# A feed-forward between two attentions: maxima scores between gate and up products, and the third gate on VectorE

## The chip, the cores and the metric

The kernel runs on one Trainium2 chip, on all 8 cores. Each core takes 2 of the 16 batches, and no core waits for another. The time is that of the slowest core, in device microseconds (us).

## The reference

Two layers follow each other on x of 16 x 512 x 128. Each adds an attention and a feed-forward to x, both taken from the same layer norm of x.

```python
xn = _layernorm(x, axis=-1)
x = x + _L0_attn_ref(xn, Q, K, V, W) + _L0_ffn_ref(xn, w_gate, w_up, w_down)
xn = _layernorm(x, axis=-1)
x = x + _L1_attn_ref(xn, Wq, Wv, Wo, bo) + _L1_ffn_ref(xn, router_w, w_gate, w_up, w_down)

# _L0_ffn_ref
gate = jnp.einsum('bsd,hd->bsh', x, wg)      # HIDDEN = 384
up = jnp.einsum('bsd,hd->bsh', x, wu)
h = jax.nn.silu(gate) * up
return jnp.einsum('bsh,dh->bsd', h, wd)
```

The first attention is causal with 16 heads of 64. The second has 16 heads of 8, with rotated queries, keys that depend on the position alone, and a softmax over all 512 positions. The second feed-forward mixes 8 experts by a router.

## The kernel before, in words

Every engine runs an order written out by hand in `program`, and semaphores tie the orders together. A core works through the first attention (`at0`) in 16 units of one batch and two heads, with the first feed-forward of batch 0 beside it. What is left of layer 0 when the last unit ends is its last output and the feed-forward of batch 1 (`ffn`). Both are done while the second attention (`at1`) starts with batch 0. This stretch between the attentions, some 12 us long, is where the change lies.

The hidden width of 384 is three tiles (`NHID` = 3), k = 0, 1, 2. For each of them:

- TensorE forms the gate product and then the up product (`tensor_gate_up`, L1137). Each is three matmuls of 128x512, since the operands are split into high and low halves in fp16.
- ScalarE takes the gate (`scalar_tanh`): L1179 writes tanh(gate / 2) to `act_gate`, L1180 writes gate / 2 to `product`.
- GpSimd forms the gated value (`gpsimd_gate`): L1185 adds 1 to `act_gate`, L1187 multiplies it by `product`. Both work in SBUF.
- VectorE multiplies by the up product, which lies in PSUM (`vector_multiply`, L1211), into `product`.
- GpSimd splits it for the down projection: L1197 (`hidden_hi`) and L1204 (`hidden_lo`). The down projection (`tensor_down`, L1148) waits for the third `hidden_lo`.

Between these stands the start of the second attention. TensorE scores for the maxima (`max_scores`, L1663), one 128x512 matmul each, into two banks in turn, so that score n waits for reduction n - 2. VectorE reduces each to a column of `at_neg_max` (`maxima`, L1899). Behind the 5th (n = 4), the 9th, and so on it packs the maxima of a head: a cast to fp16 (L1914) and a subtraction (L1916), each of 4 elements a partition, in SBUF. A packed head is turned on TensorE (L1631) and taken by ScalarE ahead of that head's scores.

The last unit of the first attention runs among it too: TensorE's weighing of the values (L873), ScalarE's yT_hi (L971), VectorE's yT_lo (`y_low`, L1055), the output projection (L886), and VectorE's addition to x (L1063).

An engine's queue is strict: an instruction that waits holds up all behind it on its engine.

Of the kernel before, what the change touches and what calls it, by code (L numbers as in the profile page):

```python
# [21 lines left out]
ALU = mybir.AluOpType  # L22
# [3 lines left out]
P = 128  # L26
CORES = 8
ALL_BATCH, SEQ, D = 16, 512, 128
# [8 lines left out]
NHID = HID // P  # L37
# [21 lines left out]
HALVES = ((0, 0), (0, 1), (1, 0))  # L59
# [29 lines left out]
def wait(eng, sem, value):  # L89

    if value > 0:
        eng.wait_ge(sem, value)
# [78 lines left out]
def program(nc, c):  # L171

    w, norm0, at0, ffn, at1, experts, beside = (
        c.weights, c.norm0, c.attention0, c.ffn0, c.attention1, c.experts, c.beside)
    expert_units = range(BATCH * E)

    x_added = at1.nth("after", "out")
    with nc.Block() as block:
        @block.sync
        def _(sp):  # L180

            w.load_first(sp)
            for u in range(UNITS):
                at0.move(sp, u)
                w.load_later(sp, u)
            experts.store(sp)

        @block.tensor
        def _(pe):
            pe.wait_ge(w.ident_ready, 5)  # L190
            warm_up(nc, c, pe, WARM_UP[0])
            norm0.first_turn(pe)
            warm_up(nc, c, pe, WARM_UP[1])
            at0.tensor_first(pe)
            at0.tensor_units(pe)

            at0.tensor_turn_last(pe)
            at0.project_out(pe, at0.last - 1)  # L200
            pe.wait_ge(at0.exp_done, 3 * 2 * UNITS)
            ffn.tensor_gate_up(pe, 0, 0)

            w.wait_constants(pe)
            pe.wait_ge(at0.pT_copied, 3 * 2 * UNITS)
            at1.tensor_maxima(pe, 0, 2)
            ffn.tensor_gate_up(pe, 0, 1)
            at1.tensor_maxima(pe, 2, 4)

            pe.wait_ge(ffn.gate_taken, 1)  # L210
            ffn.tensor_gate_up(pe, 0, 2)
            at1.tensor_maxima(pe, 4, 6)
            at0.weigh_values(pe, at0.last)
            at1.tensor_maxima(pe, 6, at1.AHEAD)
            at1.tensor(pe)


            experts.tensor_gate_up(pe, 0, 0)
            at1.turn_sums(pe, "after", at1.LAST - 1)
            at1.tensor_last_values(pe)  # L220
            experts.tensor_gate_up(pe, 0, 1)
            at1.turn_sums(pe, "after", at1.LAST)
            for u in expert_units:
                if u > 0:
                    for k in range(NFH):
                        experts.tensor_gate_up(pe, u, k)
                        if u == 1 and k == 0:
                            at1.turn_mixed(pe, "after")
                    if u == 1:
                        at1.project_out(pe, "after")  # L230
                    experts.tensor_down(pe, u - 1)
            experts.tensor_down_last(pe, expert_units[-1])

        @block.scalar
        def _(act):
            w.load_quarter(act, 0)
            w.high_half(act)
            norm0.first_high(act)
            at0.scalar_first(act)
            at0.scalar_units(act)  # L240

            at0.copy_values(act, at0.last)
            beside.scalar(act, UNITS - 1, 1)
            at0.scalar_turn_last(act)
            ffn.scalar_tanh(act, 0, 0)
            ffn.scalar_tanh(act, 0, 1)
            ffn.scalar_tanh(act, 0, 2)
            at0.y_high(act, at0.last)
            at1.scalar(act)

            at1.copy_y(act, at1.LAST - 1)
            experts.scalar_silu(act, 0, 0)
            at1.copy_y(act, at1.LAST)
            experts.scalar_silu(act, 0, 1)
            for u in expert_units:
                if u > 0:
                    for k in range(NFH):
                        experts.scalar_silu(act, u, k)
                        if u == 1 and k == 0:
                            at1.scalar_last_out(act)  # L260
                for k in range(NFH):
                    experts.scalar_high(act, u, k)

        @block.vector
        def _(dve):
            norm0.statistics(dve, 0, w.x_landed, 16)
            norm0.normalise(dve, 0)
            w.low_half(dve)
            norm0.first_low(dve)
            at0.vector_first(dve)  # L270
            at0.vector_units(dve)

            at0.add(dve, at0.last - 1)
            at1.vector_maxima(dve, range(0, 4))
            ffn.vector_multiply(dve, 0, 0)
            at1.vector_maxima(dve, range(4, 6))
            ffn.vector_multiply(dve, 0, 1)
            ffn.vector_multiply(dve, 0, 2)
            at0.y_low(dve, at0.last)
            at1.vector_maxima(dve, range(6, at1.AHEAD))  # L280
            at1.vector(dve)

            at1.take_sums(dve, "after", at1.LAST - 1)
            experts.vector_multiply(dve, 0, 0)
            at1.take_sums(dve, "after", at1.LAST)
            experts.vector_multiply(dve, 0, 1)
            for u in expert_units:
                if u > 0:
                    for k in range(NFH):
                        experts.vector_multiply(dve, u, k)  # L290
                    if u == expert_units[-1]:
                        for k in range(NFH):
                            experts.low(dve, u, k)
                    if u == 1:
                        at1.add(dve, "after", BATCH - 1)
                    experts.vector_mix(dve, u - 1, at1.spare_emptied, x_added)
            experts.vector_mix(dve, BATCH * E - 1, at1.spare_emptied, x_added)

        @block.gpsimd
        def _(pool):  # L300
            w.constants(pool)
            at1.clear(pool)
            pool.wait_ge(norm0.lo_done, 1)
            w.split(pool, 0, 2)
            for g in range(2 * UNITS):
                if g < 2 * UNITS - 1:
                    at0.normalise(pool, g)
                gpsimd_behind(pool, c, g)
            for k in range(NHID):
                ffn.gpsimd_gate(pool, 0, k)  # L310
            for k in range(NHID):
                ffn.gpsimd_high(pool, 0, k)
                ffn.low(pool, 0, k)
            at1.gpsimd(pool)

            for u in expert_units[:-1]:
                for k in range(NFH):
                    experts.low(pool, u, k)
# [789 lines left out]
class Gated:  # L1108
# [6 lines left out]
    def __init__(self, nc, c, ctx, name, n_experts, weights, down, n_hid, gate, up, out, last_out=(),  # L1115
# [8 lines left out]
        self.gate_ready, self.up_ready, self.gated_done, self.product_done, self.hi_done, self.lo_done = map(  # L1124
            sem, ("gate_ready", "up_ready", "gated_done", "product_done", "hi_done", "lo_done"))
        self.out_ready, self.added, self.stored = map(sem, ("out_ready", "added", "stored"))
        self.gate_taken, self.curve_raised = map(sem, ("gate_taken", "curve_raised"))

    def tensor_gate_up(self, pe, u, k):
        c, b, e = self.c, self.first_batch + u // self.n_experts, u % self.n_experts  # L1130
        x = [c.xT[n][:, b * SEQ:(b + 1) * SEQ] for n in range(2)]
        for m, (bank, ready, emptied) in enumerate(((self.gate[k], self.gate_ready, self.gated_done),
                                                    (self.up[k], self.up_ready, self.product_done))):

            wait(pe, emptied, self.n_hid * (u - 1) + k + 1)
            for n, (w, a) in enumerate(HALVES):
                mm = pe.matmul(bank, self.weights[w][:, e, m, k * P:(k + 1) * P], x[a], start=n == 0, stop=n == 2)  # L1137
            mm.then_inc(ready, 1)

    def tensor_down(self, pe, u, tiles=range(NB)):  # L1140
        e, j, out = u % self.n_experts, u % 2, self.out[u % len(self.out)]
# [40 lines left out]
    def gpsimd_gate(self, pool, u, k):  # L1182
# [3 lines left out]
        pool.wait_ge(self.curve_raised, self.n_hid * u + k + 1)  # L1186
        pool.tensor_tensor(curve, half_gate, curve, ALU.mult).then_inc(self.gated_done, 1)  # L1187

    def scalar_high(self, act, u, k):
        act.wait_ge(self.product_done, self.n_hid * u + k + 1)  # L1190

        wait(act, self.out_ready, u - 1)
        act.activation(self.c.hidden[u % 2][k][0][:, :], self.c.product[k][:, :], ACT.Copy).then_inc(self.hi_done, 1)  # L1193
# [9 lines left out]
        eng.wait_ge(self.hi_done, self.n_hid * u + k + 1)  # L1203
        eng.tensor_tensor(lo[:, :], self.c.product[k][:, :], hi[:, :], ALU.subtract).then_inc(self.lo_done, 1)  # L1204

    def vector_multiply(self, dve, u, k):
        dve.wait_ge(self.gated_done, self.n_hid * u + k + 1)
        dve.wait_ge(self.up_ready, self.n_hid * u + k + 1)

        wait(dve, self.lo_done, self.n_hid * (u - 1) + k + 1)  # L1210
        dve.tensor_tensor(self.c.product[k][:, :], self.c.act_gate[k][:, :], self.up[k], ALU.mult  # L1211
                          ).then_inc(self.product_done, 1)
# [890 lines left out]
```

## Time and profile before

| what | value |
|---|---|
| median of 3 runs | 386.43 us (385.88 to 386.69) |
| the profiled execution, its own time | 386.24 us |
| its span on the slowest core (core 4) | 384.2 us; the cores 382.4 to 384.2 |
| busy: TensorE, VectorE, ScalarE, GpSimd | 360.0, 263.3, 280.7, 207.1 us |
| 185.10 to 190.40 us: TensorE, VectorE, ScalarE, GpSimd busy | 5.30, 3.80, 3.43, 3.06 of 5.30 |
| 190.40 to 193.70 us | 3.15, 3.08, 0.99, 3.13 of 3.30 |
| 193.70 to 198.50 us | 2.35, 4.77, 2.32, 4.63 of 4.80 |
| mean granted TensorE clock | 0.996 to 1.000 of full speed |

Times within the span count from its start, on core 4. The three stretches of the table are that of the feed-forward's products on TensorE, that of the last weigh_values, and that up to the score of 198.53. In a timeline an instruction of 512 elements on VectorE lasts some 0.68 us, while the next one starts 0.60 us behind it; the ends overlap.

### The profile page before, as it was taken

Reading aid. Unit: us, or ns where it says so; the run is one execution under the profiler, and the core shown is the slowest. Engines: PE = TensorE matmul, PEld = TensorE weight load, DVE = VectorE, ACT = ScalarE, POOL = GpSimd, SP = SyncE. Lnnn points to the kernel's source line nnn. Section 1 sums busy time; section 2 is a strip of 40 time slices with the busy share of each in tenths; the row PEclk is TensorE's granted clock in tenths of the full one; section 3 lists DMA queues with packets and bytes.
Section 4 is the critical chain, followed back from the end, with each engine's and each line's share of the span. In section 5 each row is a group of like instructions: output and inputs, shape, how many; then the busy total and the mean of one; then the engine's idle time right before and its main releaser. Section 6 shows DMA issues by size and latency. Waiting matters only on the chain.

```text
span 384.2 us, 8433 instructions; the slowest of 8 cores (382.4 to 384.2 us)
## 1 busy us (share of the span) xinstructions
PE 360.0 (94%) x2908; PEld 206.4 (54%) x2908; DVE 263.3 (69%) x736; ACT 280.7 (73%) x638; POOL 207.1 (54%) x316
## 2 busy tenths in 40 slices
PE   7978999999999999998977999999999899999995
PEld 7445666656667666665544343333334236666663
DVE  3786666766665865666598978878887415666666
ACT  1578999999897999998645766876785766555562
POOL 5588878888898686786460546020000004656551
PEclk9999999999999999999999999999999999999999
DMA  4745554556343443330000000000000000001000
GB/s 81 256 97 139 140 131 114 121 113 132 95 105 91 103 92 84 82 83 4 0 2 2 0 2 0 3 0 2 1 0 3 0 2 2 1 2 30 0 2 27
DMA packets 15257, 20.56 MB, mean 54 GB/s; under 512 B 2800, under 2 KB 9200, under 8 KB 15216
## 3 DMA queue, kind: packets, MB, share of 16 engines
q1 hardware_dynamic: 15072, 19.78, 21.7%
q10 hardware_dynamic: 144, 0.26, 0.5%
q8 instruction: 23, 0.38, 0.4%
q14 instruction: 18, 0.15, 0.2%
HBM read 7.71 MB, written 0.52 MB: 21 GB/s over the span
## 4 chain that ended last, share of the span: by engine, by line
PE 65%; DVE 19%; ACT 6%; issue 4%; DMA 3%; POOL 2%; SPq 1%; DVEq 0%; ACTq 0%
PE psum L1137 11%; PE psum L873 7%; PE psum L1689 6%; DVE at_neg_max L1899 6%; PE psum L842 6%; PE psum L1148 5%; PE psum L1663 5%; PE psum L861 5%; PE psum L808 5%; PE psum L1676 4%; DVE psum L1036 4%; PE psum L822 3%; ACT at_prob L952 2%; DVE at_halves L1024 2%; ACT at_probT L1850 2%
## 5 line engine op out<-in xcount | busy, mean ns | idle before, releaser
L1899 DVE TENSOR_REDUCE at_neg_max<-psum 128x1 f32<-128x512 f32 x128 | 83.5, 685 | 16.9 <-PE psum L1663 16.6
L1036 DVE CUSTOM_DVE_ANT_0 psum<-psum,causal 128x512 f32<-128x512 f32 (+3 forms) x128 | 59.0, 523 | 33.5 <-PE psum L842 33.5
L1850 ACT ACTIVATE at_probT<-psum 128x1024 f32<-128x1024 f32 x64 | 62.7, 1022 | 25.4 <-PE psum L1676 25.1
L1050 POOL TENSOR_SCALAR at_prob<-at_prob,at_inv_total 128x128 f32<-128x128 f32 (+1 forms) x124 | 63.6, 531 | 30.3 <-DVE at_inv_total L1043 30.3
L952 ACT ACTIVATE at_prob<-psum,at_neg_max 128x512 f32<-128x512 f32 (+3 forms) x128 | 66.9, 547 | 10.9 <-DVE at_neg_max L1036 10.9
L1204 POOL TENSOR_TENSOR hidden_lo<-product,hidden_hi 128x512 f16<-128x512 f32 x33 | 37.6, 1157 | 39.1 <-ACT hidden_hi L1193 38.8
L1663 PE MATMUL psum<-keys,qT 128*128 128x512 f16 x128 | 45.0, 383 | 4.5 <-DVE at_neg_max L1899 3.3
L963 ACT ACTIVATE at_probT<-psum 128x512 f32<-128x512 f32 (+3 forms) x128 | 45.7, 456 | 0.5
L861 PE MATMUL psum<-ident,at_prob 128*128 128x128 f32 x320 | 41.4, 276 | 2.3 <-POOL at_prob L1050 1.9
L842 PE MATMUL psum<-at_key,at_query 128*128 128x128 f16 (+7 forms) x256 | 40.9, 299 | 1.1 <-DMA at_key<-at_halves 0.8
L1676 PE MATMUL psum<-at_qmT,keys 128*128 128x512 f16 x128 | 37.8, 380 | 2.6 <-ACT at_qmT L1817 2.5
L873 PE MATMUL psum<-at_probT,at_val 128*64 128x512 f32 (+3 forms) x256 | 38.0, 439 | 1.3 <-ACT at_probT L963 0.9
L861 PEld LDWEIGHTS psum<-ident,at_prob 128*128 128x128 f32 x320 | 34.4, 141 | 5.5 <-issue 3.1
L1689 PE MATMUL psum<-at_probT,val 128*32 128x512 f32 x256 | 33.5, 603 | 0.0
L1211 DVE TENSOR_TENSOR product<-act_gate,psum 128x512 f32<-128x512 f32 x35 | 24.0, 687 | 13.6 <-PE psum L1137 8.5
L1663 PEld LDWEIGHTS psum<-keys,qT 128*128 128x128 f16 x128 | 10.8, 96 | 41.4 <-DVE at_neg_max L1899 32.5
L1174 ACT ACTIVATE act_gate<-psum 128x512 f32<-128x512 f32 x32 | 19.1, 596 | 18.8 <-PE psum L1137 18.7
L842 PEld LDWEIGHTS psum<-at_key,at_query 128*128 128x128 f16 (+1 forms) x256 | 21.6, 98 | 18.6 <-ACT at_prob L952 1.1
L873 PEld LDWEIGHTS psum<-at_probT,at_val 128*64 128x64 f32 x256 | 16.9, 136 | 23.1 <-issue 16.9
L952 ACT ACTIVATION_READ_ACCUMULATOR at_prob<-psum,at_neg_max 128x1 f32 x128 | 28.5, 222 | 0.0
L1914 POOL CAST packed_max<-at_neg_max 128x8 f16<-128x8 f32 x8 | 1.7, 218 | 47.0 <-DVE at_neg_max L1899 47.0
L1137 PE MATMUL psum<-xT_hi,moe_hi 128*128 128x512 f16 x64 | 24.3, 379 | 0.0
(247 smaller groups left out, 794.2 us busy)
## 6 DMA issues: line engine op xcount, KB each, us to landing
at_key<-at_halves SPq DMA_DIRECT2D x60, 128.0 KB, 2.4
at_query<-at_halves SPq DMA_DIRECT2D x60, 64.0 KB, 2.0
loaded_moe<-in_moe SPq DMA_DIRECT2D x4, 512.0 KB, 4.5
loaded_moe_down<-in_moe_down SPq DMA_DIRECT2D x2, 512.0 KB, 5.0
keys<-in_keys SPq DMA_DIRECT2D x4, 256.0 KB, 3.7
loaded_qk<-in_qk SPq DMA_DIRECT2D x3, 256.0 KB, 9.1
loaded_v<-in_v SPq DMA_DIRECT2D x1, 512.0 KB, 4.7
loaded_w<-in_w SPq DMA_DIRECT2D x1, 512.0 KB, 7.9
```

What stands on the lines that cost most here:

```text
L842: mm = pe.matmul(self.place[i], query[:, i * P:(i + 1) * P], key[:, 0:(i + 1) * P], start=n == 0, stop=n == len(products) - 1)
L861: mm = pe.transpose(bank[:, at + (i - kb) * P:at + (i - kb + 1) * P], self.prob[j][i][:, kb * P:(kb + 1) * P], self.c.ident[:, :])
L873: mm = pe.matmul(self.mix_bank[j * DQ:(j + 1) * DQ, kb * P:SEQ], self.val[:, kb, j * DQ:(j + 1) * DQ], self.probT[j][kb][:, :], start=kb = ...
L952: op = act.activation(self.prob[j][i][:, :], self.place[i], ACT.Exp, bias=self.neg_max[j][:, i:i + 1], scale=-1.0, accum_out=self.total[j] ...
L1036: op = dve.tensor_tensor_reduce(out=self.place[i], in0=self.place[i], in1=mask, scale=-1.0, scalar=-MASKED, op0=ALU.add, op1=ALU.min, accu ...
L1050: op = eng.tensor_scalar(prob, prob, self.inv_total[j][:, i:i + 1], 1.0, ALU.mult, ALU.mult)
L1137: mm = pe.matmul(bank, self.weights[w][:, e, m, k * P:(k + 1) * P], x[a], start=n == 0, stop=n == 2)
L1663: pe.matmul(self.max_bank[n % 2], self.qT[:, g, t * P:(t + 1) * P], self.c.keys[:, s, 0, :], start=True, stop=True).then_inc(self.max_scor ...
L1676: mm = pe.matmul(self.s_bank[half][:, n * SEQ:(n + 1) * SEQ], self.c.keys[:, s, 1, key * P:(key + 1) * P], self.qmT[group % 2][:, :], star ...
L1689: mm = pe.matmul(self.y_bank[s * STRIP:(s + 1) * STRIP, :], self.val[:, key, g * GH + s, :], self.probT[group % 2][:, s, key, :], start=ke ...
L1850: act.activation(self.probT[group % 2][:, s, 2 * half:2 * half + 2, :].rearrange("p k t -> p (k t)"), self.s_bank[half], ACT.Exp, scale=RO ...
L1899: dve.tensor_reduce(self.neg_max[group % 2][:, t, s:s + 1], self.max_bank[n % 2], AX_X, ALU.max, negate=True).then_inc(self.max_done, 1)
```

## The change

It does two things. On TensorE, gate and up products are issued apart (`tensor_gate`, `tensor_up`), and a pair of maxima scores goes between them: gate 0, scores 0 and 1, up 0, gate 1, scores 2 and 3, gate 2, up 1, scores 4 and 5, up 2. On VectorE, a new `vector_gate` forms the third gate in one instruction, (`act_gate` + 1) x `product`, behind the 5th maxima and its packing; GpSimd forms only the first two. The third `vector_multiply` waits for the new semaphore `last_gated`.

```diff
             pe.wait_ge(at0.exp_done, 3 * 2 * UNITS)
-            ffn.tensor_gate_up(pe, 0, 0)
+            ffn.tensor_gate(pe, 0, 0)
 
             w.wait_constants(pe)
             pe.wait_ge(at0.pT_copied, 3 * 2 * UNITS)
             at1.tensor_maxima(pe, 0, 2)
-            ffn.tensor_gate_up(pe, 0, 1)
+            ffn.tensor_up(pe, 0, 0)
+            ffn.tensor_gate(pe, 0, 1)
             at1.tensor_maxima(pe, 2, 4)
 
             pe.wait_ge(ffn.gate_taken, 1)
-            ffn.tensor_gate_up(pe, 0, 2)
+            ffn.tensor_gate(pe, 0, 2)
+            ffn.tensor_up(pe, 0, 1)
             at1.tensor_maxima(pe, 4, 6)
+            ffn.tensor_up(pe, 0, 2)
             at0.weigh_values(pe, at0.last)
...
             at1.vector_maxima(dve, range(0, 4))
             ffn.vector_multiply(dve, 0, 0)
-            at1.vector_maxima(dve, range(4, 6))
+            at1.vector_maxima(dve, range(4, 5))
+            ffn.vector_gate(dve, 0, NHID - 1)
+            at1.vector_maxima(dve, range(5, 6))
             ffn.vector_multiply(dve, 0, 1)
-            ffn.vector_multiply(dve, 0, 2)
+            dve.wait_ge(ffn.last_gated, 1)
+            ffn.vector_multiply(dve, 0, 2, alone=True)
...
-            for k in range(NHID):
+            for k in range(NHID - 1):
                 ffn.gpsimd_gate(pool, 0, k)
...
+    def vector_gate(self, dve, u, k):
+        curve, half_gate = self.c.act_gate[k][:, :], self.c.product[k][:, :]
+        dve.wait_ge(self.gate_taken, self.n_hid * u + k + 1)
+        dve.scalar_tensor_tensor(out=curve, in0=curve, scalar=1.0, in1=half_gate, op0=ALU.add, op1=ALU.mult
+                                 ).then_inc(self.last_gated, 1)
```

TensorE before, from the last matmul of gate 0 to the first of gate 1: the three matmuls between are up 0, the two of L1663 the first scores.

```order
L1137 MATMUL psum<-xT_hi,ffn_lo 128x512
L1137 MATMUL psum<-xT_hi,ffn_hi 128x512
L1137 MATMUL psum<-xT_lo,ffn_hi 128x512
L1137 MATMUL psum<-xT_hi,ffn_lo 128x512
L1663 MATMUL psum<-keys,qT 128x512 [waits beside_queries_turned,at0_pT_copied,w_constants_loaded]
L1663 MATMUL psum<-keys,qT 128x512
L1137 MATMUL psum<-xT_hi,ffn_hi 128x512
```

TensorE at the same place in the changed kernel (L1137 is L1152 now, L1663 is L1686):

```order
L1152 MATMUL psum<-xT_hi,ffn_lo 128x512
L1686 MATMUL psum<-keys,qT 128x512 [waits beside_queries_turned,at0_pT_copied,w_constants_loaded]
L1686 MATMUL psum<-keys,qT 128x512
L1152 MATMUL psum<-xT_hi,ffn_hi 128x512
L1152 MATMUL psum<-xT_lo,ffn_hi 128x512
L1152 MATMUL psum<-xT_hi,ffn_lo 128x512
L1152 MATMUL psum<-xT_hi,ffn_hi 128x512
```

The two scores moved ahead of up 0; gate 1 stands where it stood.

VectorE before, from the first product of the feed-forward on. The numbers behind `product` and `act_gate` are k.

```order
L1211 TENSOR_TENSOR product0<-act_gate0,psum 128x512 [waits ffn0_up_ready,ffn0_gated_done]
L1899 TENSOR_REDUCE at1_neg_max0<-psum 128x1 [waits at1_max_scored]
L1914 CAST packed_max<-at1_neg_max0 128x4 [waits at1_strips_copied,at1_max_done]
L1916 TENSOR_TENSOR packed_max<-at1_neg_max0,packed_max 128x4 [waits at1_max_hi_done]
L1899 TENSOR_REDUCE at1_neg_max0<-psum 128x1 [waits at1_max_scored]
L1211 TENSOR_TENSOR product1<-act_gate1,psum 128x512 [waits ffn0_up_ready,ffn0_gated_done]
L1211 TENSOR_TENSOR product2<-act_gate2,psum 128x512 [waits ffn0_up_ready,ffn0_gated_done]
L1055 TENSOR_TENSOR at0_yT_lo<-psum,at0_yT_hi 128x512 [waits at0_y_hi_done]
```

VectorE at the same place in the changed kernel:

```order
L1234 TENSOR_TENSOR product0<-act_gate0,psum 128x512 [waits ffn0_up_ready,ffn0_gated_done]
L1922 TENSOR_REDUCE at1_neg_max0<-psum 128x1 [waits at1_max_scored]
L1937 CAST packed_max<-at1_neg_max0 128x4 [waits at1_strips_copied,at1_max_done]
L1939 TENSOR_TENSOR packed_max<-at1_neg_max0,packed_max 128x4 [waits at1_max_hi_done]
L1208 SCALAR_TENSOR_TENSOR act_gate2<-act_gate2,product2 128x512 [waits ffn0_gate_taken]
L1922 TENSOR_REDUCE at1_neg_max0<-psum 128x1 [waits at1_max_scored]
L1234 TENSOR_TENSOR product1<-act_gate1,psum 128x512 [waits ffn0_up_ready,ffn0_gated_done]
L1234 TENSOR_TENSOR product2<-act_gate2,psum 128x512 [waits ffn0_up_ready,ffn0_last_gated]
L1061 TENSOR_TENSOR at0_yT_lo<-psum,at0_yT_hi 128x512 [waits at0_y_hi_done]
```

One instruction came in, right behind the packing, and the third product waits for another semaphore. The line numbers moved because lines were added (L1211 is L1234 now, L1899 is L1922, L1914 and L1916 are L1937 and L1939).

GpSimd before, from its second gate on:

```order
L1187 TENSOR_TENSOR act_gate1<-product1,act_gate1 128x512 [waits ffn0_curve_raised]
L1185 TENSOR_SCALAR act_gate2<-act_gate2 128x512 [waits ffn0_gate_taken]
L1187 TENSOR_TENSOR act_gate2<-product2,act_gate2 128x512 [waits ffn0_curve_raised]
L1197 TENSOR_SCALAR hidden0_0_hi<-product0 128x512 [waits ffn0_product_done]
L1204 TENSOR_TENSOR hidden0_0_lo<-product0,hidden0_0_hi 128x512 [waits ffn0_hi_done]
L1197 TENSOR_SCALAR hidden0_1_hi<-product1 128x512 [waits ffn0_product_done]
```

GpSimd at the same place in the changed kernel:

```order
L1203 TENSOR_TENSOR act_gate1<-product1,act_gate1 128x512 [waits ffn0_curve_raised]
L1219 TENSOR_SCALAR hidden0_0_hi<-product0 128x512 [waits ffn0_product_done]
L1226 TENSOR_TENSOR hidden0_0_lo<-product0,hidden0_0_hi 128x512 [waits ffn0_hi_done]
L1219 TENSOR_SCALAR hidden0_1_hi<-product1 128x512 [waits ffn0_product_done]
L1226 TENSOR_TENSOR hidden0_1_lo<-product1,hidden0_1_hi 128x512 [waits ffn0_hi_done]
```

The two instructions on `act_gate2` are gone, and the split of the first product stands right behind the second gate.

## Rows read from the trace of the kernel before

**Rows 1.** The page, its busy line: us, share of the span, instructions.
```profile
PE 360.0 (94%) x2908; PEld 206.4 (54%) x2908; DVE 263.3 (69%) x736; ACT 280.7 (73%) x638; POOL 207.1 (54%) x316
```

**Rows 2.** The chain that ended last, 187 to 199: start, us, what.
```profile
187.17 0.63 POOL act_gate L1185
...
191.75 1.28 POOL act_gate L1187
...
197.19 0.68 DVE x L1063
...
198.53 0.39 PE psum L1663
```

**Rows 3.** Timeline of GpSimd, 189 to 199: start, us, instruction.
```profile
189.81 1.28 POOL L1187 TENSOR_TENSOR act_gate<-product,act_gate 128x512 f32<-128x512 f32 x1
191.06 0.62 POOL L1185 TENSOR_SCALAR act_gate<-act_gate 128x512 f32<-128x512 f32 x1
...
195.52 1.16 POOL L1204 TENSOR_TENSOR hidden_lo<-product,hidden_hi 128x512 f16<-128x512 f32 x1
196.65 0.62 POOL L1197 TENSOR_SCALAR hidden_hi<-product 128x512 f16<-128x512 f32 x1
197.34 1.16 POOL L1204 TENSOR_TENSOR hidden_lo<-product,hidden_hi 128x512 f16<-128x512 f32 x1
```

**Rows 4.** Timeline of VectorE, 186 to 201; in brackets, idle before and releaser.
```profile
186.86 1.29 DVE L1899 TENSOR_REDUCE at_neg_max<-psum 128x1 f32<-128x512 f32 x2 [0.82 <-PE psum L1663]
...
189.79 0.68 DVE L1211 TENSOR_TENSOR product<-act_gate,psum 128x512 f32<-128x512 f32 x1
...
190.99 0.17 DVE L1914 CAST packed_max<-at_neg_max 128x4 f16<-128x4 f32 x1
191.19 0.51 DVE L1916 TENSOR_TENSOR packed_max<-at_neg_max,packed_max 128x4 f16<-128x4 f32 x1
...
192.21 0.67 DVE L1211 TENSOR_TENSOR product<-act_gate,psum 128x512 f32<-128x512 f32 x1
193.06 0.69 DVE L1211 TENSOR_TENSOR product<-act_gate,psum 128x512 f32<-128x512 f32 x1 [0.18 <-POOL act_gate L1187]
193.66 0.68 DVE L1055 TENSOR_TENSOR at_yT_lo<-psum,at_yT_hi 128x512 f16<-128x512 f32 x1
...
196.06 0.65 DVE L1914 CAST packed_max<-at_neg_max 128x4 f16<-128x4 f32 x1
196.74 0.54 DVE L1916 TENSOR_TENSOR packed_max<-at_neg_max,packed_max 128x4 f16<-128x4 f32 x1
...
200.38 0.18 DVE L1916 TENSOR_TENSOR packed_max<-at_neg_max,packed_max 128x4 f16<-128x4 f32 x1
```

**Rows 5.** Timelines of TensorE and ScalarE, 186 to 200.
```profile
186.87 0.38 PE L1137 MATMUL psum<-xT_hi,ffn_hi 128*128 128x512 f16 x1
...
187.52 0.38 PE L1137 MATMUL psum<-xT_hi,ffn_hi 128*128 128x512 f16 x1
...
189.94 0.59 ACT L1180 ACTIVATE product<-psum 128x512 f32<-128x512 f32 x1
...
190.42 2.37 PE L873 MATMUL psum<-at_probT,at_val 128*64 128x512 f32 x16
...
192.84 0.60 ACT L971 ACTIVATE at_yT_hi<-psum 128x512 f16<-128x512 f32 x1 [2.31 <-PE psum L873]
...
198.53 0.39 PE L1663 MATMUL psum<-keys,qT 128*128 128x512 f16 x1 [1.17 <-DVE at_neg_max L1899]
...
199.35 0.22 PE L1148 MATMUL psum<-ffn_down_hi,hidden_hi 128*128 128x128 f16 x1
```

**Rows 6.** Timelines of VectorE and GpSimd, 10 to 29: instructions with two SBUF inputs.
```profile
10.85 0.68 DVE L524 TENSOR_TENSOR QK_lo<-loaded_qk,QK_hi 128x512 f16<-128x512 f32 x1
...
28.05 0.62 POOL L550 TENSOR_SCALAR QK_hi<-loaded_qk 128x512 f16<-128x512 f32 x1
28.13 0.55 DVE L635 SCALAR_TENSOR_TENSOR norm_rstd<-norm_t,norm_rstd 128x4 f32<-128x4 f32 x1
```

More of the change, by code:

```diff
@@ L1126, in __init__, with tensor_gate, tensor_up, tensor_product @@
         self.out_ready, self.added, self.stored = map(sem, ("out_ready", "added", "stored"))
-        self.gate_taken, self.curve_raised = map(sem, ("gate_taken", "curve_raised"))
+        self.gate_taken, self.curve_raised, self.last_gated = map(sem, ("gate_taken", "curve_raised", "last_gated"))
     def tensor_gate_up(self, pe, u, k):
-        c, b, e = self.c, self.first_batch + u // self.n_experts, u % self.n_experts
[L1131 to L1138, printed above, removed]
+        self.tensor_gate(pe, u, k)
+        self.tensor_up(pe, u, k)
+    def tensor_gate(self, pe, u, k):
+        wait(pe, self.gated_done, self.n_hid * (u - 1) + k + 1)
+        self.tensor_product(pe, u, k, 0, self.gate[k]).then_inc(self.gate_ready, 1)
+    def tensor_up(self, pe, u, k):
+        wait(pe, self.product_done, self.n_hid * (u - 1) + k + 1)
+        self.tensor_product(pe, u, k, 1, self.up[k]).then_inc(self.up_ready, 1)
+    def tensor_product(self, pe, u, k, m, bank):
+        c, b, e = self.c, self.first_batch + u // self.n_experts, u % self.n_experts
+        for n, (w, a) in enumerate(HALVES):
+            mm = pe.matmul(bank, self.weights[w][:, e, m, k * P:(k + 1) * P], c.xT[a][:, b * SEQ:(b + 1) * SEQ],
+                           start=n == 0, stop=n == 2)
+        return mm
     def tensor_down(self, pe, u, tiles=range(NB)):
@@ L1204, in low, with vector_multiply @@
         eng.tensor_tensor(lo[:, :], self.c.product[k][:, :], hi[:, :], ALU.subtract).then_inc(self.lo_done, 1)
-    def vector_multiply(self, dve, u, k):
-        dve.wait_ge(self.gated_done, self.n_hid * u + k + 1)
+    def vector_multiply(self, dve, u, k, alone=False):
+        if not alone:
+            dve.wait_ge(self.gated_done, self.n_hid * u + k + 1)
         dve.wait_ge(self.up_ready, self.n_hid * u + k + 1)
```

## The prediction

> **What bounds the kernel now.** I read the page's busy line first, then the chain of work that ended last around the place of the change, then the timelines of the four engines there. TensorE is busy 94% of the span [rows 1], but that is an average; the change touches some 5 us between the two attentions. There the chain does not run through TensorE. From 187.17 on it runs through GpSimd's six gate steps, the last of 191.75 ending at 193.03, then through VectorE's third product, y_low, three reductions, the packing and x at 197.19, and only at 198.53 back to a TensorE maxima score [rows 2]. The reader should see two things. GpSimd's third gate (L1187) releases VectorE's third product at 193.06, after an idle time of only 0.18 us [rows 4]. And right behind it the small packing instructions are far from small: the cast of 4 elements takes 0.65 us and the subtraction of 4 elements 0.54 us at 196.06 and 196.74 [rows 4]. Their ends, 196.71 and 197.28, are those of GpSimd's L1204 (195.52 + 1.16 = 196.68) and L1197 (196.65 + 0.62 = 197.27) [rows 3]. At 200.38, when GpSimd is idle, the subtraction takes 0.18, and at 190.99, where a GpSimd instruction is just ending, the cast takes 0.17 [rows 4]. So such a VectorE instruction, a cast or one with two SBUF inputs, waits until the GpSimd instruction under way has ended. A norm step with two SBUF inputs shows it too: 0.55 us for 4 elements from 28.13, over when GpSimd's instruction of 28.05 is [rows 6]. The products, y_low and the reductions read PSUM and show no such wait (0.67 to 0.69 each, whatever GpSimd does) [rows 4].
>
> **Step 1, TensorE.** The order changes, not the amount. A product is three matmuls of 0.215 us, 0.64 in all (186.87 to 187.52) [rows 5]. The first two maxima scores stand ahead of one product that they stood behind, so VectorE's first pair of reductions goes from 186.86 to 186.21; VectorE can take that, as it idles 0.82 us ahead of 186.86 [rows 4]. The second pair is earlier by the same 0.65; its first score needs the first reduction done, at 186.9, and is issued at 187.52, no wait. The third gate product ends 0.65 earlier, so ScalarE's copy of it, 189.94 + 0.59 = 190.53 [rows 5], ends at 189.9. The matmuls ahead of the last weigh_values are the same number, so that stays at 190.42, and ScalarE's yT_hi stays at 192.84 + 0.60 = 193.44 [rows 5].
>
> **Step 2, VectorE up to the first packing.** It gets 0.6 us ahead. The first product waits for GpSimd's first gate, which ends with the start of the next step, about 189.13, so it starts at 189.18 instead of 189.79; the reduction behind it at 189.78 and the cast at 190.38 instead of 190.99. But GpSimd's second gate step holds its turn until 189.81 + 1.28 = 191.09 [rows 3], unmoved, since nothing GpSimd waited for has moved yet. By the pattern above the cast ends at 191.12. The subtraction then meets GpSimd's next instruction. That was L1185 (0.62 us from 191.06) and will be L1197 (hidden_hi, also 0.62, its product long done). So the subtraction ends at 191.70, exactly where it ends now [rows 3, 4]. The 0.6 us are gone: the gain of the new TensorE order is eaten by a wait for GpSimd.
>
> **Step 3, the gate on VectorE.** One scalar_tensor_tensor of 128x512 with both inputs in SBUF. No such instruction of this size stands in the trace. The nearest is L524, 128x512 with two SBUF inputs: 0.68 us [rows 6], as long as the reductions and products here, which follow one another at 0.60 (two reductions are 1.29 long, and 189.79 + 0.60 is the next start). Below, I bound it by that 0.60, since every instruction of 512 elements here has it at least; above, I bound it by GpSimd's own 1.27 us for the multiplication alone [rows 3]. I take 0.60, the nearest. It is issued at 191.61 (where the reduction is now), 0.06 before L1197 ends at 191.67, so its wait is nearly nil. Behind it: reduction 192.21, second product 192.81, third 193.41, y_low 194.02. Now y_low is at 193.66. That is +0.36: 0.60 added, less the 0.25 that VectorE loses today between its second and third product (192.21 to 193.06 is 0.85, for one of 0.60) [rows 4].
>
> The Trainium skill ("SBUF — State Buffer", section "Who interferes with whom") says that a VectorE instruction with two SBUF inputs contends with a GpSimd one that reads SBUF, and that the one issued second is blocked for the whole of the other. It speaks against this change, which puts such an instruction of 512 elements where the old products had one input in PSUM. The rows show VectorE held, for small instructions alone; that GpSimd would be held by VectorE in turn, until 192.29, no row shows.
>
> **Step 4, GpSimd after it.** Two instructions less, 191.06 to 193.03, 1.94 us [rows 3]. Its first hidden_hi starts at 191.06, its first hidden_lo then 0.70 behind it, at 191.75, or if it is held by the gate, at 192.29, which ends at 192.9 or 193.45. Either way the next has to wait for the second product, 192.81 + 0.68 = 193.49, so both give the same. From 193.52 it goes at today's pitch (0.70 for hi, 1.13 for lo): lo at 194.22, hi at 195.35, lo at 196.05 to 197.21. Today the last one ends at 198.50 [rows 3]. The down projection that needs it starts at 199.35 [rows 5], so this 1.3 us is worth nothing by itself.
>
> **Step 5, the second packing.** VectorE's cast is due at 196.06 + 0.36 = 196.42. GpSimd is then in its last hidden_lo, so the cast is over at 197.24 instead of 196.71; the subtraction behind it finds GpSimd idle, takes 0.18 instead of 0.54 and ends at 197.46 instead of 197.28. x starts at 197.37 instead of 197.19, the next reduction at 197.97, and the TensorE score that waits for it at 198.71 instead of 198.53. Net +0.18 us. TensorE's own scores in between, which wait for the reductions behind y_low, are late by up to 0.36, covered by its idle 1.17 us ahead of 198.53 [rows 5]. If that cover were gone, it would be +0.36. From 198.5 on every engine waits on this pair, so I carry the +0.18 to the end.
>
> **Sum.** 386.24 (this execution) + 0.18 = 386.42. The median of the runs stands 0.19 above the profiled execution (386.43), so 386.6.
>
> **Rivals.**
> - **GpSimd gets in ahead of the gate, slower.** The gate is queued at 191.61, GpSimd's hidden_lo at 191.75: a margin of 0.14 us. If VectorE's queue comes 0.14 late, or GpSimd keeps its turn from one instruction to the next, the gate waits to 192.91 and ends near 193.5, all behind it 1.2 us later, 1.4 with the 0.18: 387.8. For it: the first subtraction is beaten by a GpSimd instruction only 0.13 ahead of it. Against: the cast of 196.06, already waiting, is let in between two GpSimd instructions [rows 3, 4]. By the skill's rule of the first to be issued, the gate gets its turn. This rival is the one in which that order falls the other way.
> - **The packings are not held any more, faster.** If the first cast and subtraction slip by GpSimd, the gate is issued at 190.68 and y_low is bound by yT_hi at 193.46, 0.2 earlier than now. With the second packing still held by the last hidden_lo (then 195.41 to 196.57) x starts at 196.72, which is -0.47: 386.0, no measurable change. With neither held, x starts at about 196.15, -1.04: 385.4, faster. Every packing under a GpSimd instruction in rows 4 was held, so this is weak.
> - **It cancels out.** A later wait on something else swallows the 0.18: 386.4. Nothing but the idle times of ScalarE and GpSimd speaks for it; VectorE and TensorE both wait on this chain.
>
> **Chances.** The forecast 0.50, cancelling out 0.15, the first packing alone free 0.07, neither held 0.11, GpSimd ahead or another wait of its kind 0.17. A measurement of this kernel can tell about 0.2%, 0.77 us, from no change; so faster 0.11, same 0.72, slower 0.17. The range leaves out the 385.4 case and takes in the slower one: 385.8 to 387.8. The forecast's own range is 386.2 to 387.0 (the gate at 0.60 with its cover gone, or 0.2 of scatter).
>
> **What would show it.** In the changed kernel: reductions 0.65 earlier and the first packing ending at the same time after GpSimd's second gate (step 2); the cast there about 0.7 us long. The gate about 0.68 us long, y_low some 0.35 later (step 3). GpSimd's last hidden_lo ending 1.3 earlier (step 4). The second cast 0.8 us long, the subtraction 0.2 (step 5), and TensorE's wait ended 0.2 later. A gate of 1.8 us means the slower rival; a first cast of 0.17 us with the gate 0.9 earlier, the faster one. What would make it wrong in sign: a packing whose wait falls away.

## The result and the profile after

| | before | changed |
|---|---|---|
| median of 13 runs each, us | 386.03 | 387.01 |
| lowest to highest, us | 385.55 to 387.87 | 386.16 to 388.31 |
| spans of the eight cores, us | 382.4 to 384.2 | 383.4 to 385.9 |

The ratio is 1.0028, with a 95% interval of 1.0017 to 1.0039: some 1.1 us slower, between 0.7 and 1.5. The forecast was +0.18 us. A few executions of the kernels run further below took 408 to 438 us, with one die at a lower granted clock; the ratios leave them out, the medians of all runs do not, so a ratio is not quite the quotient of two medians. The page of the changed kernel, its span and busy line, where an engine's busy time says as little as before [rows 1] (GpSimd has two instructions less, VectorE one more):

```profile
span 385.9 us, 8432 instructions; the slowest of 8 cores (383.4 to 385.9 us)
...
PE 361.5 (94%) x2908; PEld 207.4 (54%) x2908; DVE 263.6 (68%) x737; ACT 281.2 (73%) x638; POOL 205.6 (53%) x314
```

All timelines below are of core 4, as the rows ahead of the prediction were. Its clock zero moves between executions: the first gate curve of this feed-forward begins at 185.99 there and at 185.14 in the changed kernel. So a time of the changed kernel is first taken from 185.14, one of before from 185.99. The ScalarE rows, of before and then of the changed kernel (start, us, instruction; in brackets the idle time ahead and its releaser):

```profile
185.99 0.60 ACT L1179 ACTIVATE act_gate<-psum 128x512 f32<-128x512 f32 x1 [0.59 <-PE psum L1137]
```

```profile
185.14 0.60 ACT L1195 ACTIVATE act_gate<-psum 128x512 f32<-128x512 f32 x1 [0.59 <-PE psum L1152]
...
188.44 0.59 ACT L1196 ACTIVATE product<-psum 128x512 f32<-128x512 f32 x1
```

VectorE from its first pair of reductions to x, in the changed kernel; the rows that answer are [rows 4]:

```profile
185.36 1.29 DVE L1922 TENSOR_REDUCE at_neg_max<-psum 128x1 f32<-128x512 f32 x2 [0.17 <-PE psum L1686]
...
188.32 0.69 DVE L1234 TENSOR_TENSOR product<-act_gate,psum 128x512 f32<-128x512 f32 x1
188.93 0.68 DVE L1922 TENSOR_REDUCE at_neg_max<-psum 128x1 f32<-128x512 f32 x1
189.53 0.73 DVE L1937 CAST packed_max<-at_neg_max 128x4 f16<-128x4 f32 x1
190.30 0.54 DVE L1939 TENSOR_TENSOR packed_max<-at_neg_max,packed_max 128x4 f16<-128x4 f32 x1
190.75 0.68 DVE L1208 SCALAR_TENSOR_TENSOR act_gate<-act_gate,product 128x512 f32<-128x512 f32 x1
191.35 0.68 DVE L1922 TENSOR_REDUCE at_neg_max<-psum 128x1 f32<-128x512 f32 x1
191.95 1.27 DVE L1234 TENSOR_TENSOR product<-act_gate,psum 128x512 f32<-128x512 f32 x2
193.14 0.68 DVE L1061 TENSOR_TENSOR at_yT_lo<-psum,at_yT_hi 128x512 f16<-128x512 f32 x1
193.74 1.88 DVE L1922 TENSOR_REDUCE at_neg_max<-psum 128x1 f32<-128x512 f32 x3
195.53 0.89 DVE L1937 CAST packed_max<-at_neg_max 128x4 f16<-128x4 f32 x1
196.46 0.18 DVE L1939 TENSOR_TENSOR packed_max<-at_neg_max,packed_max 128x4 f16<-128x4 f32 x1
196.54 0.69 DVE L1069 SCALAR_TENSOR_TENSOR x<-psum,x 128x512 f32<-128x512 f32 x1
```

The first pair begins 0.22 after the curve instead of 0.87: earlier by 0.65. The first packing's subtraction ends 5.70 after it (190.84), as before (191.70 less 185.99 is 5.71). The gate follows at once and is 0.68 long, VectorE no longer idles between the second and the third product, y_low stands at 8.00 (before 7.67) and x at 11.40 (before 11.20). The cast of the second packing is 0.89 long, the subtraction 0.18.

GpSimd in the changed kernel, against [rows 3]:

```profile
188.96 1.27 POOL L1203 TENSOR_TENSOR act_gate<-product,act_gate 128x512 f32<-128x512 f32 x1
190.20 0.62 POOL L1219 TENSOR_SCALAR hidden_hi<-product 128x512 f16<-128x512 f32 x1
190.90 1.54 POOL L1226 TENSOR_TENSOR hidden_lo<-product,hidden_hi 128x512 f16<-128x512 f32 x1
192.71 0.62 POOL L1219 TENSOR_SCALAR hidden_hi<-product 128x512 f16<-128x512 f32 x1 [0.27 <-DVE product L1234]
...
195.23 1.16 POOL L1226 TENSOR_TENSOR hidden_lo<-product,hidden_hi 128x512 f16<-128x512 f32 x1
```

The gate's two pieces are gone; the hidden_lo that begins while VectorE's gate runs (190.90) takes 1.54 instead of 1.16; the last one ends 11.25 after the curve (196.39) instead of 12.51. TensorE's score that waits for the reduction behind x comes at 197.88 less 185.14, 12.74, where it was 12.54:

```profile
197.88 0.39 PE L1686 MATMUL psum<-keys,qT 128*128 128x512 f16 x1 [1.05 <-DVE at_neg_max L1922]
```

So the junction lost 0.20 us, as forecast. The rest is at the other end of the kernel. SyncE's waits in the last 8 us, of before and then of the changed kernel (engine and line, what it waits for, us in total, times, longest):

```profile
SPq L178 <- DMA out<-x: 1.9, 1, 1.9
```

```profile
SPq L178 <- DMA out<-x: 2.5, 1, 2.5
```

This is the wait for the store of the result, the last thing that the program does. It is 0.6 us longer, for the same 256 KB written from the same instruction. The DMA queues of the page, of before and then of the changed kernel (packets, MB, share):

```profile
q14 instruction: 18, 0.15, 0.2%
```

```profile
q14 instruction: 19, 0.16, 0.1%
```

One more packet of the queue that brings instructions falls inside the span. Put together by stage for all eight cores (medians, us; worked out from the trace of each core; "tenth reduction" is the one behind x; "store" is from the store's issue to SyncE's last branch; the last column is when the last packet of instructions on q14, 8192 bytes, begins, counted from the store's issue):

| | curve to y_low | curve to x | curve to tenth reduction | from there to the last product | to the store's issue | store | last instruction packet |
|---|---|---|---|---|---|---|---|
| before | 7.67 | 11.20 | 11.80 | 179.29 | 4.40 | 2.33 | +3.8 to +4.1, behind the end |
| changed | 8.00 | 11.39 | 12.00 | 179.30 | 4.40 | 2.99 | +1.16 to +1.64 |

From the curve to the end that is 197.82 and 198.69: +0.87 us, of which 0.20 at the junction, 0.66 in the store and 0.01 between. The runs' interval, 0.7 to 1.5, holds it.

### The profile page after: what moved, and what is told of

It reads as the page before. It is cut to its first block, busy times and chain, and to the rows that moved or that the text cites. A ratio compares the mean times of both kernels' runs of the same rounds, so it can differ in the third digit from the quotient of the medians.

```text
span 385.9 us, 8432 instructions; the slowest of 8 cores (383.4 to 385.9 us)
## 1 busy us (share of the span) xinstructions
PE 361.5 (94%) x2908; PEld 207.4 (54%) x2908; DVE 263.6 (68%) x737; ACT 281.2 (73%) x638; POOL 205.6 (53%) x314
## 4 chain that ended last, share of the span: by engine, by line
PE 64%; DVE 16%; ACT 10%; issue 3%; DMA 3%; SPq 2%; DVEq 0%; ACTq 0%
PE psum L1152 11%; PE psum L879 7%; PE psum L867 7%; DVE at_neg_max L1922 6%; PE psum L1712 6%; PE psum L1686 5%; PE psum L1164 5%; PE psum L1699 4%; PE psum L848 4%; ACT at_prob L958 4%; ACT at_probT L969 3%; PE psum L814 3%; PE psum L828 3%; DVE psum L1042 2%; PE psum L892 2%
## 5 line engine op out<-in xcount | busy, mean ns | idle before, releaser
L1922 DVE TENSOR_REDUCE at_neg_max<-psum 128x1 f32<-128x512 f32 x128 | 83.5, 686 | 16.3 <-PE psum L1686 15.9
L1686 PE MATMUL psum<-keys,qT 128*128 128x512 f16 x128 | 45.0, 383 | 4.7 <-DVE at_neg_max L1922 3.5
L867 PE MATMUL psum<-ident,at_prob 128*128 128x128 f32 x320 | 42.3, 280 | 1.4 <-POOL at_prob L1056 1.1
L867 PEld LDWEIGHTS psum<-ident,at_prob 128*128 128x128 f32 x320 | 35.2, 143 | 4.7 <-issue 3.1
L1686 PEld LDWEIGHTS psum<-keys,qT 128*128 128x128 f16 x128 | 10.8, 96 | 41.5 <-DVE at_neg_max L1922 32.7
L1234 DVE TENSOR_TENSOR product<-act_gate,psum 128x512 f32<-128x512 f32 x35 | 24.0, 687 | 13.4 <-PE psum L1152 8.5
L1937 POOL CAST packed_max<-at_neg_max 128x8 f16<-128x8 f32 x8 | 1.7, 218 | 47.0 <-DVE at_neg_max L1922 47.0
L1152 PE MATMUL psum<-xT_hi,moe_hi 128*128 128x512 f16 x64 | 24.3, 379 | 0.0
```

What stands on the lines that cost most here:

```text
L867: mm = pe.transpose(bank[:, at + (i - kb) * P:at + (i - kb + 1) * P], self.prob[j][i][:, kb * P:(kb + 1) * P], self.c.ident[:, :])
L1686: pe.matmul(self.max_bank[n % 2], self.qT[:, g, t * P:(t + 1) * P], self.c.keys[:, s, 0, :], start=True, stop=True).then_inc(self.max_scor ...
L1922: dve.tensor_reduce(self.neg_max[group % 2][:, t, s:s + 1], self.max_bank[n % 2], AX_X, ALU.max, negate=True).then_inc(self.max_done, 1)
```

## Experiments

Two groups of questions. Is the loss in the store caused by the length of VectorE's queue, and not by what the change does? And which of the waits for GpSimd costs what? For the first there is a filler, N one-column memsets of an unused tile on VectorE 0.8 us into the span, where VectorE waits for x, some 380 us ahead of the store. Ratios are against the kernel before, run on the same chip in turn with each kernel; its median was 387.2 us in the first four and 386.2 us in the last four.

**The kernel before with one VectorE instruction more (before_plus1).**

```
+            for i in range(1):
+                dve.memset(c.filler[:, i:i + 1], 0.0)
             norm0.statistics(dve, 0, w.x_landed, 16)
```

> The kernel before with one instruction more on VectorE, a memset of one column at its very start, where VectorE waits for x. Theory F (the changed kernel's VectorE queue is one instruction longer, so that the fetch of its last block of instructions falls into the final store, which lands in 2.9 to 3.3 us instead of 2.3): slower than before by 0.6 to 0.8 us, ratio about 1.0018, the last block fetched some 1.2 us after the final store is issued, all up to the last product as before. Rival R (the store was long by chance, or because of the semaphore numbers, and the time is lost between the attentions): ratio 1.000, store 2.3 us.

Median 387.49 us, ratio 1.0017 (1.0003 to 1.0032); the quotient of the medians is 1.0007, so that the whole time shows this effect only weakly and the stages have to carry it. The junction is that of before (tenth reduction 11.81 after the curve), and the store takes 3.20 us (median; 2.90 to 4.17), with the instruction packet at +1.16 to +1.65. SyncE's wait of core 4, the same place as above:

```profile
SPq L179 <- DMA out<-x: 2.5, 1, 2.5
```

**The changed kernel with ten more (after_plus10).** The same filler with N = 10.

> The changed kernel with ten such memsets at VectorE's start. Theory F: the last block is fetched before the final store is issued, the store lands in 2.3 us again, and what is left against the kernel before is what the stretch between the attentions costs, +0.2 us: ratio about 1.0005. Rival R: as the changed kernel, ratio about 1.0028, store 2.9 us.

Median 387.50, ratio 1.0013 (0.9998 to 1.0027). The store takes 2.34 us again, and the packet comes 1.6 to 1.9 us ahead of it; the junction keeps its 0.20 (tenth reduction 12.00).

```profile
SPq L179 <- DMA out<-x: 1.9, 1, 1.9
```

One VectorE instruction more, 380 us away, costs the kernel before 0.87 us in the store, where the change cost 0.66; ten more give it back. The page counts 736 VectorE instructions before and 737 after, and no other engine's count grew, so the packet is taken to be VectorE's. The trace doesn't name the engine of such a packet, but it bears this out. Counted with VectorE's waits and semaphore instructions, the last q14 packet begins, on each of the eight cores, when 827 of its instructions have begun: all 827 in the kernel before, 827 of 828 in the changed kernel and in before_plus1. With ten more it begins at 829 to 831 of 838, ahead of the store. The filler at N = 10 stands in all later kernels but one, so that their stores compare with the 2.33 of before.

**TensorE's new order alone (tensor_order).** The matmuls as in the changed kernel, the third gate back on GpSimd. This edit and all that follow are shown against the changed kernel.

```
-            at1.vector_maxima(dve, range(4, 5))
-            ffn.vector_gate(dve, 0, NHID - 1)
-            at1.vector_maxima(dve, range(5, 6))
+            at1.vector_maxima(dve, range(4, 6))
...
-            for k in range(NHID - 1):
+            for k in range(NHID):
                 ffn.gpsimd_gate(pool, 0, k)
```

> Only the new order on TensorE; all three gates on GpSimd as before, VectorE's order and length as before. Port theory P (VectorE's packing waits for GpSimd, whose last gate ends at the same time as before): third product, y_low and x within 0.05 us of before, ratio 1.000, store 2.3 us. Rival (the earlier maxima scores are a gain by themselves, eaten by the gate on VectorE alone): x 0.2 to 0.6 us earlier, ratio about 0.999.

Median 387.28, ratio 1.0008 (0.9994 to 1.0021). y_low 7.67, x 11.20, tenth reduction 11.80: the junction of before to 0.01 us. VectorE's timeline, where the 0.65 us go:

```profile
189.29 0.73 DVE L1934 CAST packed_max<-at_neg_max 128x4 f16<-128x4 f32 x1
190.06 0.54 DVE L1936 TENSOR_TENSOR packed_max<-at_neg_max,packed_max 128x4 f16<-128x4 f32 x1
...
191.97 0.69 DVE L1231 TENSOR_TENSOR product<-act_gate,psum 128x512 f32<-128x512 f32 x1 [0.18 <-POOL act_gate L1200]
```

The cast begins earlier and takes 0.73 instead of 0.17 [rows 4], and the third product still waits 0.18 for GpSimd's gate.

**VectorE's gate alone (gate_alone_plus10).** TensorE in the order of before, the gate on VectorE.

```
             at1.tensor_maxima(pe, 0, 2)
-            ffn.tensor_up(pe, 0, 0)
-            ffn.tensor_gate(pe, 0, 1)
+            ffn.tensor_gate_up(pe, 0, 1)
```

(likewise for the other two pairs)

> Only the third gate on VectorE; TensorE's order as before, and ten memsets at VectorE's start, which keep the block fetch out of the store. Port theory P: the gate is issued when the first packing ends, which GpSimd sets, so the stretch is as in the changed kernel: x +0.2 us against before, ratio about 1.0005. Rival (VectorE's own work sets it): y_low waits the full 0.6 us that the new order gave, x +0.6 to +0.8 us, ratio about 1.002.

Median 386.92, ratio 1.0000 (0.9985 to 1.0015). y_low 8.01, x 11.40, tenth reduction 12.01: all of the junction's loss, as in the full change.

```profile
190.07 0.17 DVE L1937 CAST packed_max<-at_neg_max 128x4 f16<-128x4 f32 x1
190.27 0.51 DVE L1939 TENSOR_TENSOR packed_max<-at_neg_max,packed_max 128x4 f16<-128x4 f32 x1
190.69 0.68 DVE L1208 SCALAR_TENSOR_TENSOR act_gate<-act_gate,product 128x512 f32<-128x512 f32 x1
```

The cast is 0.17 again, the gate where it was. TensorE's order makes no difference with the gate on VectorE either.

**GpSimd's last hidden_lo behind the packing (low_behind_packing_plus10).** The changed kernel, with GpSimd's last subtraction waiting for VectorE's second packing, so that no GpSimd instruction is under way when the packing comes.

```
             for k in range(NHID):
                 ffn.gpsimd_high(pool, 0, k)
+                if k == NHID - 1:
+                    pool.wait_ge(at1.max_packed, 2)
```

> The changed kernel with the ten memsets, and GpSimd waits ahead of its third hidden_lo until the second head's maxima are packed. Port theory P (the second packing stands still for that hidden_lo): the cast takes 0.17 us instead of 0.89, x comes 0.48 us earlier than in the kernel before (0.67 earlier than in the changed one), the down projection still does not wait: ratio about 0.999. Rival (the cast was long for another reason, the queue or its own inputs): cast 0.9 us as before, x as in the changed kernel.

Median 385.43, ratio 0.9982 (0.9968 to 0.9995). y_low 8.00, x 10.87, tenth reduction 11.47: 0.53 ahead of the changed kernel and 0.33 ahead of before. VectorE, then GpSimd, then the last matmul of TensorE's output projection:

```profile
194.94 0.16 DVE L1942 CAST packed_max<-at_neg_max 128x4 f16<-128x4 f32 x1
195.13 0.18 DVE L1944 TENSOR_TENSOR packed_max<-at_neg_max,packed_max 128x4 f16<-128x4 f32 x1
195.40 0.69 DVE L1074 SCALAR_TENSOR_TENSOR x<-psum,x 128x512 f32<-128x512 f32 x1
...
195.39 1.15 POOL L1231 TENSOR_TENSOR hidden_lo<-product,hidden_hi 128x512 f16<-128x512 f32 x1 [0.85 <-DVE packed_max L1944]
...
195.14 0.22 PE L897 MATMUL psum<-W_hi,at_yT_lo 128*128 128x128 f16 x1
```

The packing of 4 elements takes 0.16 and 0.18 where the changed kernel has 0.89 and 0.18. x follows the subtraction by 0.27 instead of 0.08. It adds what the output projection leaves in PSUM, and that now comes last: its last matmul ends at 195.36, and x starts 0.04 behind it on all eight cores, where in the changed kernel it starts 0.57 behind it. That wait for TensorE is the 0.15 that the expected 0.48 lacks. No run moved the projection itself.

**The gate ahead of the first packing, two inputs in SBUF (gate_first_sbuf_plus10).**

```
-            at1.vector_maxima(dve, range(4, 5))
+            at1.maxima(dve, 4)
             ffn.vector_gate(dve, 0, NHID - 1)
+            at1.pack_maxima(dve, 0, slice(0, 1), 1)
```

> The changed kernel with the ten memsets, and the gate on VectorE stands ahead of the first packing instead of behind it. Theory P: the gate, with two inputs in SBUF, is issued while GpSimd's second gate runs, waits for its end and takes 1.2 to 1.3 us instead of 0.68; the packing behind it meets GpSimd again; x 0.2 to 1.4 us later than in the kernel before. Rival (an instruction of 512 elements is not held): gate 0.68, x 0.47 us earlier than before.

One run, 386.52 us. y_low 8.05, x 11.45, tenth reduction 12.05: 0.25 behind before. VectorE, then GpSimd:

```profile
189.56 1.25 DVE L1212 SCALAR_TENSOR_TENSOR act_gate<-act_gate,product 128x512 f32<-128x512 f32 x1
190.74 0.58 DVE L1941 CAST packed_max<-at_neg_max 128x4 f16<-128x4 f32 x1
...
189.00 1.27 POOL L1207 TENSOR_TENSOR act_gate<-product,act_gate 128x512 f32<-128x512 f32 x1
190.24 1.06 POOL L1223 TENSOR_SCALAR hidden_hi<-product 128x512 f16<-128x512 f32 x1
```

Queued under GpSimd's gate multiplication, VectorE's gate is 1.25 long; it ends at 190.81, 0.54 behind GpSimd's end at 190.27. So it ran from about there, and GpSimd's next step is then the one held: 1.06 for what takes 0.62 elsewhere.

**The same place, the gate's second input in PSUM (gate_first_psum_plus10).** VectorE reads the gate product where TensorE left it, ScalarE's third copy falls away, and the half of the sigmoid goes into the third product.

```
+        if k == self.n_hid - 1:
+            curve.then_inc(self.gate_taken, 1)
+            return
...
-        curve, half_gate = self.c.act_gate[k][:, :], self.c.product[k][:, :]
+        curve, half_gate = self.c.act_gate[k][:, :], self.gate[k]
...
+            dve.scalar_tensor_tensor(out=self.c.product[k][:, :], in0=self.c.act_gate[k][:, :], scalar=0.5,
+                                     in1=self.up[k], op0=ALU.mult, op1=ALU.mult).then_inc(self.product_done, 1)
```

> As gate_first_sbuf_plus10, but the gate reads its half from PSUM (the factor 0.5 goes into the third product, ScalarE's third copy falls away). Theory P: with one SBUF input the gate is not held, 0.68 us, and lies wholly in the time in which the packing would wait anyway; y_low is then set by yT_hi, 0.2 us earlier than before; x 0.47 us earlier than before: ratio about 0.999. Rival (being held has nothing to do with where the inputs lie): gate 1.2 us, x later than before.

Median 385.33, ratio 0.9979 (0.9964 to 0.9993). y_low 7.48, x 10.79, tenth reduction 11.40: 0.40 ahead of before.

```profile
190.17 0.68 DVE L1215 SCALAR_TENSOR_TENSOR act_gate<-act_gate,psum 128x512 f32<-128x512 f32 x1
...
195.65 0.82 DVE L1948 CAST packed_max<-at_neg_max 128x4 f16<-128x4 f32 x1
...
189.60 1.27 POOL L1210 TENSOR_TENSOR act_gate<-product,act_gate 128x512 f32<-128x512 f32 x1
```

The gate, begun at 190.17 in the middle of GpSimd's multiplication (189.60 to 190.87), is 0.68 long: with one input in PSUM nothing holds it. That is the pair to the 1.25 of the kernel above, in the same place of VectorE's order. The second packing is held as before (0.82).

**Both, with the waiting hidden_lo (all_three_plus10).** The kernel above and GpSimd's wait for the packing.

> gate_first_psum_plus10 with GpSimd's wait ahead of the third hidden_lo. Theory P: neither the gate nor the second packing waits for GpSimd; x 0.85 us earlier than in the kernel before, ratio about 0.998, the fastest of all. Rival (TensorE's output projection or ScalarE sets x before that): x 0.5 us earlier, as in the two single ones.

Median 384.92 (384.33 to 385.71), ratio 0.9967 (0.9952 to 0.9981). y_low 7.48, x 10.35, tenth reduction 10.96: 0.84 ahead of before. VectorE's gate and the two casts:

```profile
189.40 0.68 DVE L1217 SCALAR_TENSOR_TENSOR act_gate<-act_gate,psum 128x512 f32<-128x512 f32 x1
190.00 0.17 DVE L1950 CAST packed_max<-at_neg_max 128x4 f16<-128x4 f32 x1
...
194.89 0.16 DVE L1950 CAST packed_max<-at_neg_max 128x4 f16<-128x4 f32 x1
```

This is the fastest of all that ran, faster than before and than the changed kernel. Here too x starts 0.04 behind the output projection's last matmul, on all eight cores: TensorE is what sets it now.

The stages of all of them (medians of eight cores, us) and the whole, from the curve to the end against before's 197.82, beside what the runs' ratio makes of 386:

| | y_low | tenth reduction | store | curve to end, against before | runs, against before |
|---|---|---|---|---|---|
| changed | 8.00 | 12.00 | 2.99 | +0.87 | +1.1 (0.7 to 1.5) |
| before_plus1 | 7.68 | 11.81 | 3.20 | +0.88 | +0.7 (0.1 to 1.2) |
| after_plus10 | 8.00 | 12.00 | 2.34 | +0.22 | +0.5 (-0.1 to 1.0) |
| tensor_order | 7.67 | 11.80 | 2.36 | +0.03 | +0.3 (-0.2 to 0.8) |
| gate_alone_plus10 | 8.01 | 12.01 | 2.35 | +0.24 | 0.0 (-0.6 to 0.6) |
| low_behind_packing_plus10 | 8.00 | 11.47 | 2.36 | -0.30 | -0.7 (-1.2 to -0.2) |
| gate_first_sbuf_plus10 | 8.05 | 12.05 | 2.35 | +0.26 | one run |
| gate_first_psum_plus10 | 7.48 | 11.40 | 2.34 | -0.33 | -0.8 (-1.4 to -0.3) |
| all_three_plus10 | 7.48 | 10.96 | 2.39 | -0.72 | -1.3 (-1.9 to -0.7) |

The whole of each row is its stages' sum with the two between (179.29 to 179.35, and 4.40). Each lies inside its runs' interval, the last one at its edge. The runs alone show the sign where the stages come to 0.3 us or more, and can't tell 0.2 us from nothing; the stages can, but they are of one profiled execution each. The core spans that are listed for every run have no such limit: the median of a run's eight spans, and of that over the runs that the ratio counts, differs from the kernel before's, in the order of the table from before_plus1 on, by +0.58, +0.18, +0.03, +0.28, -0.43, +0.35, -0.35 and -0.88 us.

## Why the prediction was right and wrong

**Step 1, TensorE:** held. Reductions 0.65 earlier; ScalarE's third copy at 188.44 is 3.30 after the curve instead of 3.95 [rows 5].

**Step 2, the first packing:** held. Cast 0.73 (forecast 0.74), subtraction over at the same time as before. The run with TensorE's order alone shows the same with the gate out of play: 0.65 us gained, 0.00 kept.

**Step 3, the gate:** held. 0.68 long, the lower bound of 0.60 to 1.27 in pitch; y_low +0.33 for +0.36. The upper bound was reached in another place (1.25, in gate_first_sbuf_plus10), so the range of this price was no formality: it depends on what GpSimd has under way. What no row had shown, GpSimd held by VectorE in turn, the changed kernel shows: hidden_lo 1.54 instead of 1.16 under the gate. By the Trainium skill ("SBUF — State Buffer", section "Who interferes with whom") a VectorE instruction with two SBUF inputs contends with a GpSimd one that reads SBUF and the second to be issued waits for the whole of the first, while a VectorE instruction with at most one SBUF input doesn't contend. The measured pair, 1.25 (two inputs in SBUF) and 0.68 (one in PSUM), agrees.

**Step 4, GpSimd:** held. Its last hidden_lo ends 1.26 earlier (1.3 forecast), and the later kernel that delays it on purpose is faster, so that the time was worth nothing there.

**Step 5, the second packing:** held. Cast 0.89 (0.82 forecast), subtraction 0.18, x +0.19 over the cores for +0.18. Delaying the hidden_lo removed the wait and brought x from 11.39 to 10.87.

**The sum:** this is the step that failed. "From 198.5 on every engine waits on this pair, so I carry the +0.18 to the end" is borne out as far as the store's issue (+0.21: 0.20 and 0.01 behind it). Then the sum ends, as if the store had to take what it took. It took 2.99 for 2.33: a term of +0.66 that the sum doesn't have, more than three times its only one. That a VectorE instruction had been added was in Step 3; that its queue's length decides when its last instructions are fetched was in no rival. before_plus1 shows that term alone, with no other part of the change, and after_plus10 takes it away.

**The rivals.** GpSimd ahead of the gate: fell, the gate is 0.68 long, though the median of 387.0 lies between the forecast and this rival's 387.8, for another reason. The packings not held: fell, as every packing instruction under a GpSimd one was held, 0.51 to 0.89. It cancels out: fell, the 0.20 is in every kernel with the gate behind the first packing and GpSimd not made to wait (12.00, 12.00, 12.01).

**The range and the chances.** The range held the time, but in part by luck. The 386.6 lies only 0.4 below the 387.01 because it starts from 386.43, the median of three runs, which is 0.40 above the 386.03 of thirteen; in the change itself +0.18 was forecast and some +1.1 measured. And the upper end of the range was there for a wait on GpSimd, not for a longer store. The prediction gave no measurable change 0.72, with 0.2% as what can be told; the runs say slower by 0.28%.

Open: why one core in eight runs 1 to 2 us longer than the others in some executions (385.9 on core 7, others 383.4 to 384.8), in kernels with and without the packet in the store. In this one most of it lies ahead of the feed-forward: core 7 comes to the first gate curve at 186.46, the others at 184.42 to 185.67. What makes it so no run shows.

## What to carry to other kernels

Follow the sum to the last branch, not to the last computation, and count the instructions of each queue: here one more placed an instruction fetch in the closing store. Where VectorE and GpSimd work side by side, an instruction of VectorE with both inputs in SBUF, or a small cast, cost in these traces what GpSimd had left to do on top of its own time; leave one input in PSUM, or let the GpSimd instruction that isn't urgent wait. A move of matmuls that gives VectorE its input earlier was worth nothing here, since the next thing in VectorE's queue waited for GpSimd.

## What the runs showed of the hardware

The final store is 256 KB in packets of 512 bytes. In the kernel before, the last of them lands 1.96 to 1.99 us after the issue, the first at some 0.9; with an 8192-byte packet of the instruction queue inside (begun at +1.16 to +1.64 and 0.3 to 0.75 us long) it is 2.42 to 2.90. Where the packet begins at +1.16 to +1.23, the added time, against the same core before, is its length within 0.2 us, in the changed kernel and in before_plus1 alike (up to 1.75 for a packet of 1.80); the three that begin at +1.42 to +1.65 add 0.3 to 0.6 more than their length, which nothing here explains. The Trainium skill ("Runtime: NRT & Kernel Launch", section "Instruction fetch mechanics") calls the cost of crossing into the next block of instructions mostly hidden. Up to the store's issue that is so here: the stages between the junction and the store agree to 0.01 us. The store, behind which nothing else stood, was the longer for it, by 0.66 us in the median core of one kernel and 0.87 in another.

VectorE's gate with both inputs in SBUF, issued while a GpSimd instruction is under way, gets in between that one and GpSimd's next, and GpSimd's next is then the longer: 1.06 for 0.62 in gate_first_sbuf_plus10, 1.54 for 1.16 in the changed kernel.
